# Five stage borders of a six-stage layer kernel: the order of loads, constants, splits and stores

### What does this kernel compute?

```python
STAGES = ["ffn_moe", "attention", "ffn_moe", "ffn_gelu", "scan_mixer", "ffn_gelu"]
# ffn_moe, with n = layernorm(x)
x1, x3 = silu(n @ w_gate[e]), n @ w_up[e]              # 8 experts and one shared unit pair
x += 0.5 * (sum(comb[t, e] * (x1 * x3) @ w_down[e]) + sigmoid(n @ se_gate) * shared(n))
# attention, 16 heads of 16
x += softmax(tril_as_zero(q @ k.T) / sqrt(T)) @ v @ Wo
# ffn_gelu: router over 8 experts of 128 to 512 hidden, top 2, and one shared expert
h = n @ down_w + down_b
out = sum_k gate_k * (sum_e gelu(gelu(h * mask_e) @ w1[e] + b1[e]) @ w2[e] + b2[e])
out += 0.1 * shared(h)
x += 0.5 * (out @ up_w + up_b + gelu(n) @ core_w + core_b)
# scan_mixer: a selective scan of 16 states along the sequence
```

### What does the change do?

- Start: the wait before the first stage covers the first chunk of x and five small tensors only, no longer the weights of the first three units and the second chunk of x. ScalarE and VectorE split those weights later: after the transposed chunk is kept, and after `choose`.
- In the second `ffn_moe` TensorE multiplies the first unit ahead of transposing the gates.
- Attention: GpSimd instead of VectorE sets the three rows of -1, and only the turning of the maxima waits for them. The four output projections of the last step write to four banks, not one.
- `ffn_gelu`: the norm of chunk 0 comes first and its result is made by VectorE, constants of biases follow. The stage `split_weights` is gone, its instructions run inside the first `ffn_gelu`. The sum `every` is made in the first `ffn_gelu` alone, in two halves around the first units, and is kept for the second.
- Output: the chunks are stored from inside the last stage, two chunks behind the gates, the last two after their sums.

```diff
             norm_apply(0)
+            choose(0)
             if raw:
                 weights_low(slice(0, FIRST_UNITS), 0)
-            choose(0)
             weigh(0)
             hidden(0, 0, 0)
...
             act.sem_inc(s_silu, 2)
+            for k in range(KD):
+                keep_half(0, 0, k)
             if raw:
                 weights_high(slice(0, FIRST_UNITS), 0)
-            for k in range(KD):
-                keep_half(0, 0, k)
             tanhs(0)
             keep_gates(0, 0)
...
             turn_half(0, 1)
             route(0, 0)
+            if not raw:
+                up(0, 0, 0)
             turn_gates(0)
-            up(0, 0, 0)
+            if raw:
+                up(0, 0, 0)
             up(0, 0, 1)
...
             def constants_of_biases():
 
-                dve.tensor_reduce(b2_sum[:, :], w["b2"][:, 0:E1], AX.X, ALU.add).then_inc(once, 1)
-                dve.tensor_scalar(shared_b2[:, :], w["b2"][:, E1:E1 + 1], 0.1, None, ALU.mult).then_inc(once, 1)
                 dve.tensor_tensor(end_sum[:, :], w["up_b"][:, :], w["core_b"][:, :], ALU.add).then_inc(once, 1)
-                dve.wait_ge(once, 3)
-                dve.tensor_tensor(b2_all[:, :], b2_sum[:, :], shared_b2[:, :], ALU.add).then_inc(once, 1)
+                dve.wait_ge(once, 1)
                 for t in range(CT):
                     dve.tensor_scalar(end_bias[:, t, :], end_sum[:, :], 0.5, None, ALU.mult).then_inc(once, 1)
-                dve.wait_ge(once, 4 + CT)
+                dve.wait_ge(once, 1 + CT)
                 dve.sem_inc(s_bias, 1)
-                dve.wait_ge(s_gb1, 2)
-                dve.tensor_tensor(gelu_b1_lo[:, :, :], gelu_b1_twice, gelu_b1_hi[:, :, :].bitcast(F32), ALU.subtract).then_inc(s_gb1, 1)
+                if raw:
+                    dve.tensor_reduce(b2_sum[:, :], w["b2"][:, 0:E1], AX.X, ALU.add).then_inc(once, 1)
+                    dve.tensor_scalar(shared_b2[:, :], w["b2"][:, E1:E1 + 1], 0.1, None, ALU.mult).then_inc(once, 1)
+                    dve.wait_ge(once, 3 + CT)
+                    dve.tensor_tensor(b2_all[:, :], b2_sum[:, :], shared_b2[:, :], ALU.add).then_inc(once, 1)
+                    dve.wait_ge(s_gb1, 2)
+                    dve.tensor_tensor(gelu_b1_lo[:, :, :], gelu_b1_twice, gelu_b1_hi[:, :, :].bitcast(F32), ALU.subtract).then_inc(s_gb1, 1)
 
             def constants():
                 dve.wait_ge(s_every, 1)
+                dve.wait_ge(once, 4 + CT)
                 dve.tensor_tensor(every[:, :], end[:, 0, 0:1], b2_all[:, :], ALU.add).then_inc(s_everyd, 1)
...
+            norm(0)
+            dve.wait_ge(s_rstd, 1)
+            for t in range(CT):
+                last = dve.tensor_scalar(xn[:, t, :], x[:, t, :], mean_var[:, t, 0:1], rstd[:, t:t + 1], ALU.subtract, ALU.mult)
+            last.then_inc(s_xn, 1)
             constants_of_biases()
-            for c in range(2):
-                for t in range(CT):
-                    norm_stats(c, t)
-                norm_gather(c)
+            for n, (whole, part, rest) in enumerate(raw):
+                dve.wait_ge(s_wh, n + 1)
+                dve.tensor_tensor(rest[:, :, :], whole[:, :, :], part[:, :, :].bitcast(F32), ALU.subtract).then_inc(s_wl, 1)
             choose(0)
             pick(0)
             hits(0)
             low_h(0, 0)
             weigh(0)
-            constants()
-            dve.wait_ge(s_everyd, 1)
+            norm(1)
+            dve.wait_ge(s_gb1, 1)
             for u in range(3):
                 hidden(0, 0, u)
                 if u:
                     low(0, 0, u - 1)
+            if raw:
+                constants()
+                dve.wait_ge(s_everyd, 1)
...
             for c in range(CHUNKS):
                 chunk(c)
+                if store and c >= 2:
+                    sp.wait_ge(s_add, c)
+                    store(sp, c - 2)
+            if store:
+                for c in range(CHUNKS - 2, CHUNKS):
+                    sp.wait_ge(s_add, c + 2)
+                    store(sp, c)
 
         @block.gpsimd
         def _(pool):
+            def inverse(c):
+                pool.wait_ge(s_var, c + 1)
+                pool.tensor_tensor(rstd[:, :], var_eps[:, :], const["minus_half"][:, 0:CT], ALU.pow).then_inc(s_rstd, 1)
+
+            def add_bias(c):
+                here = x[:, tiles(c, 0, CT), :]
+                pool.tensor_tensor(here, here, end_bias[:, :, :], ALU.add).then_inc(s_xb, 1)
+
             def chunk(c):
-
                 here = x[:, tiles(c, 0, CT), :]
                 wide = lambda a: a.broadcast_to([P, CT, D])
-                pool.wait_ge(s_var, c + 1)
-                pool.tensor_tensor(rstd[:, :], var_eps[:, :], const["minus_half"][:, 0:CT], ALU.pow).then_inc(s_rstd, 1)
-                if not (isinstance(c, int) and c == 0):
-                    pool.wait_ge(s_T, c * KD)
+                inverse(c)
+                pool.wait_ge(s_T, c * KD)
                 pool.tensor_tensor(xn[:, :, :], here, wide(mean_var[:, :, 0:1]), ALU.subtract).then_inc(s_centred, 1)
                 pool.wait_ge(s_rstd, c + 1)
-                pool.wait_ge(s_centred, c + 1)
+                pool.wait_ge(s_centred, c)
                 pool.tensor_tensor(xn[:, :, :], xn[:, :, :], wide(rstd[:, :].rearrange("p (t a) -> p t a", a=1)), ALU.mult).then_inc(s_xn, 1)
-                pool.tensor_tensor(here, here, end_bias[:, :, :], ALU.add).then_inc(s_xb, 1)
-
+                add_bias(c)
+
+            inverse(0)
             pool.wait_ge(s_bias, 1)
-            chunk(0)
+            pool.wait_ge(s_xn, 1)
+            add_bias(0)
             with pool.Fori(1, CHUNKS) as c:
...
-            act.activation(gelu_b1_hi[:, :, :], gelu_b1_twice, ACT.Copy).then_inc(s_gb1, 1)
+            if raw:
+                act.wait_ge(s_gb1, 1)
+                act.activation(gelu_b1_hi[:, :, :], gelu_b1_twice, ACT.Copy).then_inc(s_gb1, 1)
+            for whole, part, rest in raw:
+                act.activation(part[:, :, :], whole[:, :, :], ACT.Copy).then_inc(s_wh, 1)
             for k in range(KD):
                 keep_half(0, k)
...
-
-                pe.wait_ge(s_gb1, 3)
-                for u in range(HT1):
+            def constants(units):
+
+                if units[0] == 0:
+                    pe.wait_ge(s_gb1, 3)
+                for u in units:
                     for weight, b, first, stop in (("w2_lo", gelu_b1_hi, True, False), ("w2_hi", gelu_b1_lo, False, False),
                                                    ("w2_hi", gelu_b1_hi, False, True)):
                         last = pe.matmul(end[:, 0, 0:2], w[weight][:, u, :], b[:, u, :],
                                          start=(u == 0 and first), stop=(u == HT1 - 1 and stop))
-                last.then_inc(s_every, 1)
+                if units[-1] == HT1 - 1:
+                    last.then_inc(s_every, 1)
 
             def turn_half(c, k):
                 if k == 0:
...
             h_out(0)
-            constants()
+            if raw:
+                pe.wait_ge(s_wl, len(raw))
+                constants(range(HT1 // 2))
+            up(0, 0, 0)
             turn_gates(0)
-            for u in range(3):
+            for u in range(1, 3):
                 up(0, 0, u)
+            if raw:
+                constants(range(HT1 // 2, HT1))
             chunk(0, 0, first=True)
             chunk(1, 1)
             with pe.Fori(2, CHUNKS - 2, 2) as c:
...
-def split_weights(nc, raw_and_halves):
...
-            for raw, high, low in raw_and_halves:
-                act.activation(high[:, :, :], raw[:, :, :], ACT.Copy).then_inc(s_high, 1)
-
-        @block.vector
-        def _(dve):
-            for n, (raw, high, low) in enumerate(raw_and_halves):
-                dve.wait_ge(s_high, n + 1)
-                dve.tensor_tensor(low[:, :, :], raw[:, :, :], high[:, :, :].bitcast(F32), ALU.subtract).then_inc(s_low, 1)
-            dve.wait_ge(s_low, len(raw_and_halves))
...
+        last_out = [misc[:, :], a_ps[:, 0, :], a_ps[:, 1, :], b_ps[:, 0, :]]
...
             pool.memset(masked_out[:, T - 1:T], 0.0).then_inc(s_ones, 1)
-            pool.wait_ge(s_ones, 4)
+            for i in range(2):
+                pool.wait_ge(s_ones, 1 + i)
+                pool.memset(ks[i][QK_ROWS:QK_ROWS + M_ROWS, :, :], -1.0).then_inc(s_ones, 1)
+            pool.wait_ge(s_ones, 3)
             step(0, first=True)
...
                         b = (it - 1) // HG
                         where = x[:, bass.ds(b * BT + 2 * p, 2), :]
-                        dve.tensor_tensor(where, misc[:, :].rearrange("p (a d) -> p a d", a=2), where, ALU.add).then_inc(s_used, 1)
+                        bank = last_out[p] if it is STEPS else misc
+                        dve.tensor_tensor(where, bank[:, :].rearrange("p (a d) -> p a d", a=2), where, ALU.add).then_inc(s_used, 1)
...
-            dve.memset(max_of[:, :, :, :], -3e38).then_inc(s_ones, 1)
-            for i in range(2):
```

(70 more changed lines are left out.)

### What did one profiled run look like?

How to read it: one execution, slowest core, us unless ns; L and a number is a source line. 1 busy time by engine, 2 the same in 40 slices (tenths; PEclk the granted TensorE clock), 3 DMA queues, 4 the chain that set the end, 5 groups by cost and what they waited for, 6 DMA issues and landing times. The chain is left out here.

```text
span 2907.1 us, 42998 instructions
## 1 busy us (share of the span) xinstructions
PE 2585.4 (89%) x12792; PEld 1660.6 (57%) x12792; DVE 2054.0 (71%) x4098; ACT 1415.8 (49%) x2628; POOL 771.5 (27%) x734
## 2 busy tenths in 40 slices
PE   6999988599999999599998799996878788699997
PEld 5888865244444444388887677773323233277775
DVE  4666658677777775256665578876899999768775
ACT  3333223166666666223332466754455555357664
POOL 1011000023333333210100122204676767612120
PEclk9999989599999999699999799997898988889999
DMA  5212125413222231121121011101112212011012
GB/s 159 66 44 73 59 67 184 122 50 75 72 68 72 74 74 46 37 97 66 44 73 37 30 59 59 58 30 61 59 59 77 63 62 68 24 59 59 30 58 87
DMA packets 146941, 193.33 MB, mean 67 GB/s; under 512 B 22849, under 2 KB 85249, under 8 KB 146561
## 3 DMA queue, kind: packets, MB, share of 16 engines
q1 hardware_dynamic: 146816, 191.84, 21.9%
HBM read 164.88 MB, written 26.51 MB: 66 GB/s over the span
## 5 line engine op out<-in xcount | busy, mean ns | idle before, releaser
L1676 DVE TENSOR_REDUCE a_max_of<-a_a 128x1 f32<-128x512 f32 (+3 forms) x608 | 382.7, 659 | 137.6 <-PE a_a L1756 81.0
L1604 ACT ACTIVATE a_probs<-a_b 128x512 f32<-128x512 f32 (+3 forms) x768 | 334.8, 498 | 146.0 <-PE a_b L1768 114.1
L2117 POOL TENSOR_TENSOR a_hc<-a_h,a_c_ring 128x512 f32<-128x512 f32 x256 | 324.7, 1275 | 83.6 <-DVE a_h L2043 72.0
L759 DVE SCALAR_TENSOR_TENSOR a_hid<-a_u,a_gelu_b,a_gate_bc 128x512 f32<-128x512 f32 x320 | 236.7, 743 | 124.4 <-ACT a_u L934 97.1
L374 ACT ACTIVATE a_silu<-a_x 128x512 f32<-128x512 f32 x160 | 95.6, 597 | 461.0 <-PE a_x L464 461.0
L2278 PE MATMUL a_y<-a_hc,w_ident 128*128 128x512 f32 x512 | 308.9, 704 | 6.5 <-POOL a_hc L2117 5.8
L2182 ACT ACTIVATE a_decay<-a_delta,a_a_neg 128x512 f32<-128x512 f32 x256 | 182.7, 720 | 220.8 <-DVE a_h L2043 213.6
L233 DVE TENSOR_TENSOR a_prod<-a_silu,a_x 128x512 f32<-128x512 f32 x160 | 109.9, 687 | 235.8 <-PE a_x L470 234.4
L1752 PE MATMUL a_a<-a_k_stack,a_q_stack 96*128 96x512 bf16 (+3 forms) x768 | 237.0, 347 | 39.2 <-DVE a_k_stack L1723 24.4
L934 ACT ACTIVATE a_u<-a_u,w_f_b 128x512 f32<-128x512 f32 x336 | 220.2, 656 | 104.6 <-PE a_u L1034 103.2
L1768 PE MATMUL a_b<-a_q_stack,a_k_stack 99*128 99x512 bf16 (+3 forms) x768 | 199.7, 335 | 12.0 <-ACT a_probs L1604 7.3
(11 more groups left out here) (245 smaller groups left out, 6088.9 us busy)
## 6 DMA issues: line engine op xcount, KB each, us to landing
a_gate_bc<-gate_rows SPq DMA_DIRECT2D x288, 256.0 KB, 4.6
a_c_ring<-c_rows SPq DMA_DIRECT2D x128, 256.0 KB, 3.2
qk_parts<-a1i_parts SPq DMA_DIRECT2D x96, 128.0 KB
v_rows<-a1i_v_pad SPq DMA_DIRECT2D x8, 1024.0 KB, 5.8
a_v_group<-v_rows SPq DMA_DIRECT2D x16, 512.0 KB, 4.5
a_inv_wide<-den_rows SPq DMA_DIRECT2D x64, 128.0 KB, 2.7
a_q_stack<-qk_parts SPq DMA_DIRECT2D x32, 192.0 KB, 3.0
a_k_stack<-qk_parts SPq DMA_DIRECT2D x96, 64.0 KB, 3.0
```

What stands on the lines that cost most here:

```text
L759: dve.scalar_tensor_tensor(out=out, in0=act_out, scalar=gelu_b1[:, u:u + 1], in1=gate_bc[:, e, :], op0=ALU.subtract, op1=ALU.mult).then_in ...
L1604: act.activation(probs[:, j % 2, h, lo:hi], b_ps[:, n % 3, lo % HALF:(hi - 1) % HALF + 1], ACT.Exp, scale=float(T) ** -0.5).then_inc(s_exp, 1)
L1676: dve.tensor_reduce(max_of[:, lo // HALF, heads[0]:heads[-1] + 1, i], a_ps[:, n % 2, 0:len(heads) * (hi - lo)].rearrange("p (h k) -> p h k ...
L2117: pool.tensor_tensor(hc[:, s % 4, :], h[:, s % 4, :], c_ring[:, i % RING, :], ALU.mult).then_inc(s_hc, 1)
```

### How long did it take before?

| what | value |
|---|---|
| median of 3 runs | 2900.98 us (2897.55 to 2903.59) |
| the profiled execution, its own time | 2908.95 us |
| span of its profile | 2907.1 us |
| TensorE matmul busy | 2585.4 us, 89% of the span |
| VectorE busy | 2054.0 us, 71% |
| ScalarE busy | 1415.8 us, 49% |
| GpSimd busy | 771.5 us, 27% |
| mean granted TensorE clock | 0.928 of full speed |
| HBM traffic | 66 GB/s over the span |

### Faster or slower?

Change in run time: -1.6%.

The changed kernel takes 2853.98 us (2853.00 to 2856.54, four runs) against 2900.61 before: a ratio of 0.984 with a 95% interval of 0.9828 to 0.9852, so 46.6 us less, between 43 and 50.

What follows compares the result with a forecast made beforehand. No engine bounds the stage borders: one works while others wait, so serial instructions count in full. Seven terms sum to 42.5 us, giving 2858; with 2 allowed for reappearing waits, 2860 us, between 2849 and 2873.

Steps and rivals of the forecast that it cites:

- 2 less for waits that might reappear: Behind the gates: an allowance of 2 us, set against the 42.5 us sum, for waits that come back.
- only the last chunk's store remains: End of kernel: of 14.2 us from issuing eight stores, about 3 to 4 stay; 11 us off.
- the feared way to a slower kernel: Last stage: stores and copies delay the gates' way through DRAM, 6 us in each of eight chunks; about 2908; slower 0.01.
- The first GELU stage: Its border: weight split beside norm and router 9.5 less 1 to 2, norm ahead 1.8, VectorE for GpSimd 2.4; 15 us.
- up to 2 for the half of the sum made elsewhere: First GELU stage: it pays half the constant sum again elsewhere, costing up to 2 us.
- The second GELU stage: Its border: norm ahead of biases 1.8, VectorE instead of GpSimd 2.4, no constant sum 4.8; 9 us off.
- the constant sum: Second GELU stage: it holds TensorE 12.59 us ahead of the gates' transposition; some 7.8 of waiting stays, 4.8 come off.
- The norm order: Both GELU stages: norm ahead of the biases worth 1.8 us, VectorE instead of GpSimd for the normalised chunk 2.4.
- Attention's end: Last step of attention: three returns of 0.78 us from VectorE go; 2.3 us off.
- Attention's start: Before attention: the second memset ends at 540.1, the loads about 537.5; 2.6 us off.
- The start: Kernel start: VectorE begins near 6.7 instead of 11.97, but three splits of 0.9 follow the scores; 2.3 us net.
- The second `ffn_moe`: First unit ahead of the gates: gains 0.3 us, since later gates eat what the earlier unit gives.

### Why was the prediction right in its time and off in four of its terms?

The forecast was 2860 us, made of 42.5 us in seven terms less 2 for waits that might reappear. The kernel took 2853.98, 46.6 us less than before. The main cause is that serial work at the stage borders went or moved beside other work: of 42.7 us that eight traces show in the stretches between additions to x (the kernel before, the changed kernel and six kernels between them, each border's mean as it was less its mean as changed), the two GELU borders hold 21.7 and the stores 11.7. The GELU changes alone took 21 us off, and putting the stores back behind the last stage cost 12.5. The 2 us allowed for waits that reappear were not needed on top of the terms; the waits that did come stand inside the stretches.

No run ties the 3.9 us between 42.7 and 46.6 to the change. Attention's first and third steps between additions take 37.5 to 37.7 us or 40.5 to 41.0, the long ones with a granted TensorE clock of 0.91 to 0.92 instead of 1.00. The kernel before had two in its trace and the changed kernel none; but of two other traces with attention as before one had one and one had none, and of four others with attention changed two had one. These are too few to say that the change has no part in it; but the changes of attention alone took 6 us off, not more than the 7.6 of its two borders. The scan varied between 436.9 and 442.6 us with no change at all.

Step by step:

- The end, "only the last chunk's store remains", 11 us off: right. The tail fell from 16.5 to 4.7 us, and the chunks beside the inner stores kept their time to 0.01 us. With that the feared way to a slower kernel, stores in the gates' way, is out.
- The first GELU stage, 15 forecast: 15.3. The split's own stage cost 9.5 us, up to VectorE's next instruction (ScalarE's came 0.3 earlier). Moved inside it cost 2.36 us of waiting before the hidden projection instead of 0.28, because VectorE reads the router's result only after 5.8 us of splitting; the forecast had 1 to 2, for another reason (ScalarE's copies). Putting the stage back cost 7.2. The forecast's up to 2 for the half of the sum made elsewhere did not show: from the first gated unit to the first addition to x it takes 64.0 to 65.2 us before and after. That 15.3 is so near is in part luck: as it was, the border took 116.7 in two traces and 112.5 in the third, where the sum ran partly at the higher clock.
- The second GELU stage, 9 forecast: 6.4. The failed term is the constant sum. The forecast took its 12.59 us from one trace, where TensorE ran at 1.2 GHz all through it, against 7.8 for what stays (7.5 in the trace after). With the same instructions the other two traces that have this border as it was show 9.5 and 9.7 us in the chain, part of it at 2.4 GHz. How long the gates, once made, wait for their transposition shows what the sum holds up: 5.76 us in the trace of before, 2.65 and 2.88 in those two, 0.80 without the sum. So the term is 3.0 in the mean and not 4.8, from 1.9 to 5.0 by the clock; the sum made again, together with the first unit ahead of the gates, cost 3.7. Another 0.9 us was lost behind the gates: from the first gated unit to the first addition it took 64.8 instead of 63.9 us, and the cause of that stays open. The norm order gave its share as forecast: from the last addition to the hidden projection 19.05 us became 14.69.
- Attention's end, 2.3 forecast: 4.2. The three returns of 0.78 us from VectorE went, as forecast. What was left out: projections that follow each other without a gap are 1.7 us apart at the lower clock instead of 2.08 plus the return, and the last ran in 1.14 us at a clock that had risen. It rose before the last one in all five traces with four banks, and in none of the three with one bank.
- Attention's start, 2.6 forecast: 3.4 in the means, with a scatter of 1 to 2 us before and after. In the traces of before and after, from GpSimd's memset to the first score 8.9 us became 6.2, 2.7 less against the forecast's 2.6, and the first score is released by the load it named.
- The start, 2.3 forecast: 2.8. Work begins 5.3 us earlier and 2.6 us of splits return on the path. (Before, the splits lay ahead of VectorE's 5.65 us of idle time, not in it as the forecast said; without them the idle time is 8.25.) Alone it was not to be told from no change by the time (ratio 0.9986 to 1.0003).
- The second `ffn_moe`, 0.3 gained forecast: 1.1 lost in the means. The step "later gates eat what the earlier unit gives" held. The rows after show the gates' transposition, the first hidden unit and the first product of the down weights:

```profile
1203.95 0.60 PE L450 MATMUL a_misc<-w_ident,a_gates 128*9 128x128 f32 x4
1210.46 0.69 DVE L238 TENSOR_TENSOR a_hid<-a_prod,a_gate_bc 128x512 f32<-128x512 f32 x1 [2.66 <-DMA a_gate_bc<-gate_rows]
1213.22 0.39 PE L485 MATMUL a_acc<-f_down_lo,a_hid_hi 128*128 128x256 f32 x1 [3.02 <-DVE a_hid_lo L244]
```

  The transposition waits behind twelve matmuls, and comes 19.8 us after attention's last addition instead of 17.8; TensorE, 3.7 us ahead at the first unit, idles 3.02 us before the first product. That product comes at about the same time in both orders, 28.5 to 29.3 us after the addition, in the mean 0.2 earlier in the new one. What the forecast left out is the clock behind this idle time. Windows of the changed kernel, before and behind the first product, and then of the kernel with the GELU changes alone, behind the same product (from and to in us, busy time of PE, PEld, DVE, ACT and POOL with their counts, then the granted clock, the share of the DMA engines and GB/s):

```profile
1209.80:1213.20 3.40, 0.40 (x2) 0.00 (x0) 2.70 (x5) 1.72 (x3) 0.00 (x0) 1.00 0.61 170
1213.20:1216.70 3.50, 3.48 (x16) 3.20 (x17) 3.32 (x10) 0.02 (x1) 0.00 (x0) 0.61 0.70 194
```

```profile
1227.20:1230.70 3.50, 3.50 (x22) 3.10 (x21) 3.17 (x7) 0.46 (x1) 0.00 (x0) 1.00 0.95 311
```

  In all four traces of the new order TensorE idles 2.5 to 3.0 us there, the granted clock falls to 1.2 GHz about 1 us behind it and for some 3 us, and the way from the first product to the first addition takes 46.2 to 46.8 us. In the old order it idles not at all before that product; three traces, among them the one with attention's changes alone, keep 2.4 GHz from there and take 44.1 to 45.0, and the fourth takes 46.7, with a fall some 10 us later, behind 1.8 us of idle time. The order alone was not tried, so that it brings the fall is likely, not shown.

Attention's two terms were too small by 2.7 together, those of the second GELU stage and the second `ffn_moe` too large by 4.0, and the other three too small by 1.5: that the sum came out at 42.7 owes something to luck.

### What carries over to other kernels?

At a border between stages, price each instruction by the wait that ends last there. An instruction taken from an engine that would then wait for another is worth at most its time less that wait. A step put ahead of the one that starts a round trip through DRAM delays the trip: here most of the 3.7 us that the first unit gained came back as idle time, with a lower clock behind it. Small terms of a border are best read as stretches between marks that both kernels have, from several traces: the whole time of two runs differed by more than some of the terms. A price that hangs on the granted clock is a range, not a number.

### What did the runs show of the hardware?

The sum of 60 products with two columns each took 13.58 us of the timeline three times, with a granted clock of 0.50, and about 10.47 four times, with the same instructions. Where the changed kernel made it again in the second GELU stage, the clock was 0.76 in its first 6.5 us and fell to 0.50 in the last 4.2, although TensorE was busy all the time. The Trainium skill's page "TensorE: Matmul & The Clock Gate" says in "What's actually happening" that the throttled state is the default and that activity releases it. The rise at attention's end, where the projections of the changed kernel follow each other without a gap, agrees: the granted clock is 0.50 from 1179.0 to 1182.0 us and 0.72 in the 2.2 us behind. What makes it fall from 0.76 to 0.50 while the trace shows TensorE busy, no run here separates.

One addition of 128x1 on VectorE took 2.10 us in the first GELU stage, as long as GpSimd's addition over 1024 columns beside it still ran (until 1579.46, VectorE's ended at 1579.48); in the kernel before, with GpSimd idle, the same took 0.16. The page "SBUF — State Buffer" of the Trainium skill, "SBUF: two separate sides", describes this as an exclusive lock between a GpSimd operation and one of VectorE with two inputs from there; the trace agrees.
